# A fourth zero product at the opening, one output product in the last group of heads, and a head's transposes behind those of LN2

**Profiler page.** One profiled execution on the slowest core, in us unless ns is written; L12 is line 12 of the kernel. 1 busy time (PEld: TensorE's weight loads), 2 busy tenths in 40 slices (PEclk: granted clock), 3 DMA queues, 4 the chain that ended last, 5 costly groups with the idle time before them and its releaser, 6 DMA issues.

```text
span 288.8 us, 4844 instructions; the slowest of 8 cores (285.2 to 288.8 us)
## 1 busy us (share of the span) xinstructions
PE 277.7 (96%) x1762; PEld 247.6 (86%) x1762; DVE 181.5 (63%) x451; ACT 145.2 (50%) x328; POOL 73.5 (25%) x87
## 2 busy tenths in 40 slices
PE   7599999999999989999999999999999999999996
PEld 2498788888889779989889899889978899989995
DVE  2779997575434876888548658446684476423563
ACT  2446454337525185688445667225673265333541
POOL 0100002024200326584048531115644132000000
PEclk9689999999999999999999999999999999999999
DMA  6970000971100003141023350001293000000001
GB/s 164 281 247 2 1 0 28 273 264 39 36 0 2 18 3 93 52 111 39 2 73 100 85 180 1 2 0 36 75 284 155 0 1 2 0 2 0 0 2 36
DMA packets 8470, 19.45 MB, mean 67 GB/s; under 512 B 1024, under 2 KB 1792, under 8 KB 8064
## 3 DMA queue, kind: packets, MB, share of 16 engines
q1 hardware_dynamic: 8304, 19.01, 21.8%
q10 hardware_dynamic: 144, 0.14, 0.7%
HBM read 16.53 MB, written 2.36 MB: 65 GB/s over the span
## 4 chain that ended last, share of the span: by engine, by line
PE 88%; DVE 6%; DMA 2%; ACT 1%; issue 1%; POOL 0%; DVEq 0%; ACTq 0%; POOLq 0%
PE bank L69 24%; PE bank L71 24%; PE bank L70 24%; PE bank L1183 5%; PE bank L720 2%; DMA xs<-in_x 2%; PE bank L612 2%; PE bank L1258 1%; PE bank L1312 1%; PE bank L1355 1%; PE bank L1199 1%; PE bank L549 1%; DVE prob L1687 1%; DVE p_t L1702 1%; DVE ln_stats L492 1%
## 5 line engine op out<-in xcount | busy, mean ns | idle before, releaser
L1114 POOL TENSOR_SCALAR prob<-prob,inv_sum 128x128 f32<-128x128 f32 (+7 forms) x32 | 23.9, 747 | 89.4 <-DVE inv_sum L1798 89.3
L1108 POOL TENSOR_TENSOR w_split<-w_raw,w_split 128x512 fp32r<-128x512 f32 x26 | 33.4, 1292 | 22.4 <-ACT w_split L1469 22.4
L69 PE MATMUL bank<-keys,q_abs 128*128 128x512 f32 (+2 forms) x88 | 31.6, 359 | 0.3 <-DVE q_abs L1660 0.3
L71 PE MATMUL bank<-keys,q_abs 128*128 128x512 f32 (+2 forms) x88 | 30.7, 349 | 0.0
L70 PE MATMUL bank<-keys,q_abs 128*128 128x512 f32 (+2 forms) x88 | 30.6, 348 | 0.0
L1515 ACT ACTIVATE p_t<-bank 128x384 fp32r<-128x384 f32 (+3 forms) x48 | 21.4, 473 | 17.6 <-PE bank L1183 17.6
L69 PE MATMUL bank<-p_t,value 128*128 128x512 f32 (+2 forms) x80 | 30.0, 374 | 0.2 <-DVE p_t L1702 0.2
L1496 ACT ACTIVATE prob<-prob,minus_max 128x128 f32<-128x128 f32 (+7 forms) x32 | 24.8, 775 | 8.9 <-DVE minus_max L1687 8.8
L71 PE MATMUL bank<-p_t,value 128*128 128x512 f32 (+2 forms) x80 | 28.9, 361 | 0.0
L70 PE MATMUL bank<-p_t,value 128*128 128x512 f32 (+2 forms) x80 | 28.8, 360 | 0.0
L69 PE MATMUL bank<-ffn_y_t,w_ug 128*128 128x512 f32 (+1 forms) x72 | 28.0, 389 | 0.2 <-DVE ffn_y_t L626 0.2
(11 more groups left out here) (175 smaller groups left out, 734.8 us busy)
## 6 DMA issues: line engine op xcount, KB each, us to landing
raw_ug<-in_ug SPq DMA_DIRECT2D x12, 256.0 KB, 6.3
w_dn_spill<-q_abs SPq DMA_DIRECT2D x1, 2048.0 KB, 9.8
w_raw<-in_wo SPq DMA_DIRECT2D x8, 256.0 KB, 3.1
q_abs<-w_dn_spill SPq DMA_DIRECT2D x1, 2048.0 KB, 10.1
w_raw<-in_wv SPq DMA_DIRECT2D x6, 256.0 KB, 3.6
w_raw<-in_wq SPq DMA_DIRECT2D x6, 256.0 KB, 2.6
w_raw<-in_wk SPq DMA_DIRECT2D x6, 256.0 KB, 2.7
xs<-in_x SPq DMA_DIRECT2D x4, 256.0 KB, 8.3
```

The costliest lines, as they stand in the source:

```text
L69: nc.tensor.matmul(out, lhs[HI], rhs[HI], start=start, stop=False, **kw)
L71: return nc.tensor.matmul(out, lhs[LO], rhs[HI], start=False, stop=stop, **kw)
L1108: nc.gpsimd.tensor_tensor(split(*a, LO), w_raw[:, n % RAW, :], split(*a, HI).bitcast(F32), ALU.subtract).then_inc(w_lo, 1)
L1114: nc.gpsimd.tensor_scalar(row, row, inv_sum[:, u % KT:u % KT + 1], 1.0, ALU.mult, ALU.mult)\
```

**Old kernel.**

| | us |
|---|---|
| time, median of 3 runs (range) | 289.51 (289.05 to 290.07) |
| the profiled execution's own time | 290.57 |
| its span on the slowest core, core 3 | 288.8 |

**Reference program.**

```python
x = x + 0.5 * ffn(layernorm(x))     # Hadamard transform, gate/up, silu, Hadamard transform, down
x = x + attn(layernorm(x))          # q, k, v; softmax(clip(q k / sqrt(128)) + mask); z = p v; sum over heads of z Wo
x = x + 0.5 * ffn(layernorm(x))     # the same weights
```

**Patch.**

- The opening has four zero products of 128x512 in place of three.
- The product `out` of pair 3 (the last of the second group of heads) stood in group 2 of heads at g = 7. It now stands in group 3, the last, at g = 2, between the scores and bias of unit 26 and the transposes of unit 23. The split of the Wo weights of pair 4 moves with it.
- The transposes of unit 1 (`turn`, 1), with the copies of their results on ScalarE and VectorE, stood behind the q products of the second half of the tokens. They now stand directly behind the second transposes of LN2, ahead of the bias of unit 3 and those q products.

```diff
-WARM_UP = 3
+WARM_UP = 4
...
     add("bias", 2)
     add("ln2_turn", 1)
+    add("turn", 1)
     add("bias", 3)
     q_items(0, 0, 1)
     q_items(0, 1, 1)
-    add("turn", 1)
     add("exp", 2)
...
             add("mix", 0, 0, 1)
+        late_out = quad == QUADS - 1 and g == 2
+        if late_out:
+            add("out", before - 1)
         if u >= HG + LAG:
             add("turn", u - LAG)
...
-            if g == 7 and quad < QUADS - 1:
+            if g == 7 and quad < QUADS - 2:
                 add("out", before + 1)
                 add("weight", "o", before + 2)
+            if late_out:
+                add("weight", "o", before)
```

**Estimate beforehand.** The slowest core, core 3 at 288.8 us, was taken to set the time, bound by TensorE, 96% busy. Savings of 0.5 + 1.1 + 0.5 + 0.2 = 2.3 us take 289.5 to 287.2 us, range 286.0 to 289.2.

**Effect.** The kernel now needs 0.57% less time.

The changed kernel takes 287.66 us, median of 4 runs (287.59 to 287.82). The ratio to the time before is 0.9943, with a 95% interval of 0.9917 to 0.9968, so the kernel is 1.65 us faster, and the interval runs from 0.9 to 2.4 (the medians alone, 289.51 and 287.66, are 1.85 apart). The forecast was 287.2 us. Three executions of the experiments further down, in which a whole die lost over 10 us, are left out of the medians of die 0 (cores 0 to 3) there.

What follows compares the result with a forecast made beforehand.

Steps and rivals of the forecast that it cites:

- The clock falls behind the idle stretch: Opening, core 3: TensorE idles 2.52 us before the transposes, clock falls to 0.5; a fourth zero product halves the idle time.
- The price of that, 1.6 us: Core 3's opening: 0.5 us from first transposes to gate products, 1.1 us in the twelve gate products, given back.
- The fourth product's delay of cores with early tokens: Opening of cores 4 and 7: transposes delayed by up to a microsecond, with over 3 us in hand.
- The moved output product fills TensorE's wait of 0.55 us: Before the transposes of unit 23: the twelve-pass output product, 1.4 us, fills the wait; 0.5 us saved.
- The transposes of unit 1 fit into the wait for the own tokens: Wait for the own tokens' copy: ScalarE's 0.28 us copy leaves the chain between q products and scores; 0.2 us saved.
- The other side: Clock still falls on the latest core; moved product delays unit 23's transposes and mixing 0.9 us: 290.0 us; slower 0.06.

**Why the prediction was right, and which of its terms were off.**

The forecast was 2.3 us faster, 287.2 us; measured were 287.66 and a gain of 1.65 us (0.9 to 2.4). **The main cause is two-fold: the fourth zero product kept TensorE's clock from falling in the opening on cores with late tokens, and the two moved steps shortened TensorE's course by 0.5 us on every core.** With the fourth product alone the kernel took 0.9979 of the time before (0.9962 to 0.9996), with the moves alone 0.9977 (0.9956 to 0.9999). These ran on a second chip, whose clock also sinks to 0.81 in stretches behind the opening; on its die 0, which loses less by that, the slowest core gained 0.85 us by the product, 0.55 by the moves, and 1.4 by both.

- *The clock falls behind the idle stretch; a fourth product halves that stretch, and the clock holds.* The outcome was right, the reason was not. Core 3's granted clock before was 0.50 from 10 to 16 us (the page's slices, 0.6 and 0.8, are means over 7.2 us). Over three profiled executions with three products (the kernel before, the moves alone, and tokens held back by one more load) the clock fell on all 16 cores whose first transposes started at 7.25 us or later, and on none of the 8 that started at 7.15 or earlier. With four products, over four executions, it fell on 2 of 32 cores, which started at 9.17 and 9.54, and held on all that started at 9.08 or earlier. So the fourth product moved the latest start that keeps the clock from about 7.2 to about 9.1 us. The length of the idle stretch does not tell them apart: with three products the clock fell behind 0.73 us on one core and held behind 1.14 on another, and with four it held behind 2.15 us and fell behind 1.40. With the tokens held back on every core, three products took 2.0 us longer than four (1.0 on the slowest core of die 0). The Trainium skill says in "TensorE: Matmul & The Clock Gate", section "What's actually happening", that the throttled clock is the default and activity releases it; the trace agrees: three zero products took 1.71 us each on core 3 before, and six in a row took 6.87 to 8.28 us, 1.15 to 1.38 each. The profile's clock row reads 1.00 over those first products, so it is their lengths alone that tell it.
- *The price of that, 1.6 us: 0.5 before the gate products and 1.1 in them.* A little small for one core, too large for the time. A core whose transposes started at 9.08 with four products began its gate products 4.05 us later and took 1.50 us for the first twelve; core 3 before, from 9.11, took 4.81 and 2.58. So the two parts are 0.76 and 1.08. The first was forecast as 0.5 because core 7, the yardstick, had its first transposes stretched too (0.86 us, where core 0 took 0.63). But the end is the slowest core's, and the cores whose clock had held gain nothing: alone, the fourth product gave 0.85 us on the slowest core of that die and 0.6 of the time (0.1 to 1.1). This is the term that was too large: the sum took the whole loss of one core for the gain of the time, and took it off the median of 289.51 us, where the execution with that core had taken 290.57.
- *The fourth product's delay of cores with early tokens is free, as they have over 3 us in hand.* It cost no time in the profile after, but the reserve was wrong, and not everywhere was the delay free: it was counted against the span that the change itself was to remove. After the change the zero products stand on the chain that ended last on cores 4 and 6 alone; their transposes start at 7.73 and 7.12, and they end at 285.1 and 284.4, so 0.5 and 1.2 us are in hand. Of the two slowest, at 285.6, core 1 waits for its tokens, and core 0 for the down weights, which land at 13.63. On the second chip, with the fourth product alone, they do stand on that chain on three of the four cores of die 0, the slowest there at 288.6. With six zero products the reserve is used up: the clock held on every core, and the slowest core of die 0 still took 1.6 us more than with four.
- *The moved output product fills TensorE's wait of 0.55 us: 0.5.* The wait is gone; 0.20 us of it came back before the transposes of unit 21, which the product's absence brought forward into VectorE's work. Net 0.34, the stretch going from 12.82 us to 12.46 to 12.49 on all eight cores. The profiles of the other kernels have the same lengths, with the moves and without them.
- *The transposes of unit 1 fit into the wait for the own tokens: 0.2.* Right, 0.2 on all eight cores (9.13 to 9.14 us before, 8.93 to 8.97 after).
- *The other side, the moved product pushing the transposes of unit 23 back by 0.9 us, for 290.0.* Not seen: they begin 9.62 us behind those of unit 20, in place of 9.94. Nor do its terms give 290.0: 289.5 and 0.9, less the 0.2 of unit 1, make 290.2, and the 1.4 us that the product no longer takes at its old place was left out.

On the first chip the moves are thus read from both profiles, 0.5 of the 1.65 us. What stays open is how the rest, about 1.1 us (an estimate from these two), splits between the clock and the chance of the tokens' landing: in the profile after, no core started its transposes later than 8.09 us, where core 3 before started at 9.11. That the clock was at full with a start of 9.08 is shown on the second chip alone. Open too is why it is the start of the transposes, and not the idle time, that sorts the cores.

**What to carry to other kernels.**

Look at the granted clock core by core where an engine waits for its first data: a core with late data pays twice, for the wait and for the slow clock behind it, and one more filler product took the second away (four products instead of three) for starts up to 9.08 us. Filler that outlasts the wait delays the cores whose data came early, 1.6 us on the slowest core of a die with six products in place of four; and a reserve counted against the slowest core is gone once that core is mended. A step that waits for a late load holds up all that stands behind it in the same engine's list, as the sums over the down weights did on core 0. A product moved into a wait is worth the wait less what opens where it stood: 0.54 less 0.20 here.

**What the runs showed of the hardware.**

- An idle stretch need not be long: before, core 6 idled 0.73 us between zero products and transposes and 1.10 behind them, and its clock fell to 0.5 over 10 to 12 us; core 0 idled 1.14 and 1.11 and kept 1.00. The start of the transposes told the two apart, the length of the gap did not. TensorE's timeline of core 6 before, and below it that of core 0:

```profile
7.25 0.63 PE L549 MATMUL bank<-small,y 128*128 128x128 f32 x4 [0.73 <-DVE y L536]
8.98 1.70 PE L612 MATMUL bank<-signed,had 128*128 128x256 f32 x8 [1.10 <-DVE signed L569]
10.48 1.05 PE L549 MATMUL bank<-small,y 128*128 128x128 f32 x4
```

```profile
6.86 0.63 PE L549 MATMUL bank<-small,y 128*128 128x128 f32 x4 [1.14 <-DVE y L536]
8.60 1.19 PE L612 MATMUL bank<-signed,had 128*128 128x256 f32 x8 [1.11 <-DVE signed L569]
9.62 0.60 PE L549 MATMUL bank<-small,y 128*128 128x128 f32 x4
```

- On the second chip the clock had a third value behind the opening. Stretches of core 0 of the changed kernel there (from:to in us, length, busy time of each engine, granted clock, DMA share, GB/s):

```profile
16.00:17.00 1.00, 1.00 (x11) 1.00 (x10) 0.85 (x2) 0.33 (x2) 0.00 (x0) 1.00 1.09 365
...
18.00:19.00 1.00, 1.00 (x8) 0.96 (x8) 0.90 (x3) 0.68 (x2) 0.00 (x0) 0.81 0.66 264
...
26.00:28.00 2.00, 2.00 (x10) 1.64 (x9) 1.90 (x4) 1.23 (x2) 0.00 (x0) 0.81 0.00 0
...
30.00:35.00 5.00, 5.00 (x22) 3.72 (x21) 4.86 (x10) 1.86 (x4) 0.00 (x0) 1.00 0.00 0
```

TensorE is busy throughout, and the clock goes from 1.00 to 0.81 and back. The same kernel shows 1.000 over the whole span of every core in the profile on the first chip. The Trainium skill has in "TensorE: Matmul & The Clock Gate", section "Seeing it yourself", a peak-current limit of 13/16, or 81.2%, for a die with three or more cores in dense matmuls. The 0.81 agrees; that it lifts under a busy TensorE, and that the first chip's eight busy cores don't show it, does not.
